# A post-norm transformer block with two attentions: the first attention's scores moved from two steps ahead to three, its exponentials to the end of ScalarE's step, its projections to other steps

## The chip, the cores and the metric

The kernel runs on one core of a Trainium2 chip. Its engines work at the same time and meet through semaphores: TensorE (PE in the profile; its weight loads are PEld), VectorE (DVE), ScalarE (ACT), GpSimd (POOL) and SyncE (SP), which here issues the transfers. The metric is the device time of one execution in microseconds (us). The kernel before takes 3639.32 us, the median of three runs (3637.88 to 3642.22).

## The reference

x is 8 sequences of 256 rows of 128 numbers. The first half of the block is an attention of 64 heads of 64 numbers in 8 groups, with a sliding window of 128 and one "sink" logit for each head, then a layer norm; the second half is six layers of local attention (16 heads, window 32) and a feed-forward, each with a residual, then a layer norm. The change touches the first attention alone:

```python
G = H // HK                                     # 64 heads, 8 key heads: 8 heads share one k and v
q = (x @ Wq.T + bq).reshape(B, S, H, HD).transpose(0, 2, 1, 3)
k = (x @ Wk.T + bk).reshape(B, S, HK, HD).transpose(0, 2, 1, 3)
v = (x @ Wv.T + bv).reshape(B, S, HK, HD).transpose(0, 2, 1, 3)
k = jnp.repeat(k, G, axis=1)
v = jnp.repeat(v, G, axis=1)
scores = jnp.einsum('bhqd,bhkd->bhqk', q, k) * scale
allowed = (qi >= kj) & (qi - kj < WINDOW)
scores = jnp.where(allowed[None, None], scores, neg)
logits = jnp.concatenate([scores, sink], axis=-1)
probs = jax.nn.softmax(logits, axis=-1)[..., :-1]
o = jnp.einsum('bhqk,bhkd->bhqd', probs, v)
return o.transpose(0, 2, 1, 3).reshape(B, S, H * HD) @ Wo.T + bo
...
x = _layernorm(x + _L0_attn_ref(x, ...), axis=-1)
x = _layernorm(x + _L0_ffn_ref(x, ...), axis=-1)
```

## The kernel before, in words

The program has two stages, the first attention and then the six layers, with a barrier between them. Nothing is scheduled by a planner: each engine has its own function, and the order of its work is written out by hand.

**The loops.** A batch is one sequence. A batch has 8 groups (one key head and its 8 query heads), so there are 64 groups. `all_batches` and `all_groups` unroll the first and the last group of a batch and loop over the others two at a time. A group is "first" (the very first), "head" (the first of another batch), "mid", "turn" (the last of a batch that has one behind it) or "last".

**The steps.** A group has 8 steps, i = 0 to 7. A step handles one item h: two heads (a pair of heads shares a 128-row q tile) and one of the two blocks of 128 query rows, t = h % 2. An even item sees 128 keys for each of its two heads, an odd item 256, so the odd items are twice as wide. Two steps, even and odd, make up one pair of heads; there are 4 pairs in a group and 256 in the stage.

**The stations of an item**, each in a ring of buffers:

- TensorE, `scores(h)`: q times k into bank `B_S[t]`, 256 or 512 columns (L1415).
- VectorE, in `att_dve`: for each head, mask, scale and running minimum into `s_m` and `row_min` (L463).
- ScalarE, `exponentials(h)`: the exponential of `s_m` into `p_e`, one instruction for each head (L506).
- TensorE, `tr(h)`: 2 or 4 transposes of `p_e` into bank `B_T[t]` (L1422).
- The copy of these to `p_t`: VectorE for even items (L474), ScalarE for odd ones (L522).
- TensorE, `pv(h)`: `p_t` times v, 65 columns, into bank `B_O` (L1442). An even item has 4 passes, an odd one 8.
- VectorE, once for each pair: denominator, reciprocal and `o_n` (L488, L492, L495).
- TensorE, two transposes of `o_n` (L439), which ScalarE copies to `o_t` (L535); these lie in `B_T[0]`, the bank of the even items' transposes.
- TensorE, the output projection of `o_t` with Wo, accumulated in bank `B_Y` (L447).

**The projections.** In between, TensorE makes the next q and k tiles from x and the weights, n = 0 the keys of a group and n = 1 to 4 its four q tiles, three matmuls each (L1326 to L1328). ScalarE copies them out with a bias, the keys in two halves of 64 partitions (L883), a q tile in one instruction (L888). The table `A_SIDE` names (step, n, ahead), where ahead is 1 for a tile of the next group; `A_TURN` is the same for a "turn" group, in which x of the next batch is also turned (`AX_AT`) and v projected (`AV_AT`). The layer norm of a batch lies in the next batch's "head" group, at the steps `AZ_AT`, `AS_AT` and `AN_AT` of VectorE.

**What sets the order.** `att_pe`, `att_dve` and `att_act` write out one step for TensorE, VectorE and ScalarE. They serve both attentions, and read `a.ahead` (how many steps ahead the scores run) and `a.ring` (how many buffers the exponentials have). The first attention has `A = Att("w_", GH, 2, 2)`, the second `B = Att("l_", LH, 3, 4)`. With ahead 2, TensorE's step i is: projection, scores(i+2), tr(i), pv(i-1), then the transposes of `o_n` in an odd step or the output projection in an even one; ScalarE's step i begins (behind the projection's copy) with the exponentials of i+1. With ahead over 2, an even step of TensorE has pv(i-1) ahead of tr(i), and ScalarE's step ends with the exponentials of i+ahead-1.

Three waits matter below. `tr(i)` of an even step waits until `o_t` of the pair before has been copied out of the shared bank (`a.o_sb`). `pv` of an even item waits until `o_n` of the pair before has been computed out of `B_O` (`a.o`). In ScalarE, a q tile's copy waits for the scores that used its buffer last (`A.scores`).

## Time and profile before

| | us |
|---|---|
| median of the runs (3) | 3639.32 |
| the profiled execution's own time | 3642.16 |
| its span, first to last instruction | 3640.2 |
| TensorE busy in the span | 3385.2 (93%) |
| ScalarE | 2708.4 (74%) |
| VectorE | 2477.2 (68%) |
| GpSimd | 1786.8 (49%) |

The page cuts the span into 40 slices of 91 us; a digit is the busy share in tenths. The first attention fills slices 1 to 13:

```profile
PE   7999999999999699998999999999999999999996
PEld 6888888888888488877887878887887778887885
DVE  4666666566665577777777767776778767777775
ACT  5676766766766588887878878877788877887874
POOL 0000000000000577777677767776777777777672
PEclk9999999999999699999999999999999999999998
```

A busy share of TensorE is not its share of peak: the ends of its matmuls are modelled and reach past the start of the next one. How long a piece of its work takes is therefore read here from start to start. A start is a time of the trace; the number behind it is a duration.

### The profile page before, as it was taken

How to read it: one execution, taken by the hardware profiler on the slowest of the kernel's cores; microseconds unless marked ns; L12 is line 12 of the kernel's file. 1: busy time of each engine (PE TensorE's matmuls, PEld its weight loads, DVE VectorE, ACT ScalarE, POOL GpSimd, SP SyncE). 2: the span in 40 equal slices, each digit the busy share in tenths (PEclk: the TensorE clock that was granted, in tenths of full speed). 3: DMA queues.
4: the chain of work that ended last, by engine and by line, in shares of the span. 5: the costliest groups of instructions: out<-in, count | busy, mean ns of one | idle time of the engine just before them, and what ended most of it. 6: DMA issues, size and time to landing. Idle time of an engine off the chain costs nothing.

```text
span 3640.2 us, 93225 instructions
## 1 busy us (share of the span) xinstructions
PE 3385.2 (93%) x23496; PEld 2876.3 (79%) x23496; DVE 2477.2 (68%) x8983; ACT 2708.4 (74%) x6677; POOL 1786.8 (49%) x2082
## 2 busy tenths in 40 slices
PE   7999999999999699998999999999999999999996
PEld 6888888888888488877887878887887778887885
DVE  4666666566665577777777767776778767777775
ACT  5676766766766588887878878877788877887874
POOL 0000000000000577777677767776777777777672
PEclk9999999999999699999999999999999999999998
DMA  3001000010101000000000000000000000000000
GB/s 106 36 37 40 37 38 37 37 38 37 40 37 57 19 5 5 3 11 26 4 4 8 28 8 4 8 28 7 3 3 11 25 8 4 8 28 7 4 4 15
DMA packets 62375, 78.95 MB, mean 22 GB/s; under 512 B 30070, under 2 KB 41972, under 8 KB 60916
## 3 DMA queue, kind: packets, MB, share of 16 engines
q1 hardware_dynamic: 61940, 74.13, 5.9%
q8 instruction: 153, 2.51, 0.3%
q14 instruction: 282, 2.31, 0.2%
HBM read 24.85 MB, written 1.05 MB: 7 GB/s over the span
## 4 chain that ended last, share of the span: by engine, by line
PE 63%; issue 10%; POOL 9%; ACT 8%; DVE 7%; ACTq 1%; DMA 1%; DVEq 0%; POOLq 0%; SPq 0%
PE bank L1442 9%; PE bank L1415 9%; PE bank L1516 7%; PE bank L447 6%; PE bank L1499 5%; PE bank L1422 5%; PE bank L1326 4%; PE bank L1328 4%; PE bank L1327 4%; POOL r_s L770 3%; PE bank L1507 3%; PE bank L1491 3%; PE bank L439 3%; POOL rinv L772 2%; PE bank L1536 2%
## 5 line engine op out<-in xcount | busy, mean ns | idle before, releaser
L506 ACT ACTIVATE p_e<-s_m,row_min 128x128 f32<-128x128 f32 (+2 forms) x2560 | 954.3, 425 | 7.3 <-DVE row_min L463 2.9
L463 DVE CUSTOM_DVE_ANT_0 s_m<-bank,mask_l,q_neg 128x128 f32<-128x128 f32 (+1 forms) x1536 | 498.2, 361 | 376.3 <-PE bank L1499 352.3
L522 ACT ACTIVATE p_t<-bank 128x256 f32<-128x256 f32 (+2 forms) x1024 | 462.7, 452 | 353.4 <-PE bank L1422 244.5
L1516 PEld LDWEIGHTS bank<-v_both,p_t 128*128 128x128 f32 x4608 | 597.3, 192 | 119.2 <-ACT p_t L522 77.4
L772 POOL TENSOR_TENSOR rinv<-sfl,neg_half 128x8 f32<-128x8 f32 x384 | 682.8, 1778 | 0.0
L1516 PE MATMUL bank<-v_both,p_t 128*128 128x65 f32 x4608 | 613.6, 269 | 49.9 <-ACT p_t L522 38.6
L463 DVE CUSTOM_DVE_ANT_0 s_m<-bank,mask_w,sink_g 128x128 f32<-128x128 f32 (+1 forms) x1024 | 387.6, 415 | 398.0 <-PE bank L1415 396.7
L545 POOL TENSOR_TENSOR row_sink<-row_min,rows_b 128x4 f32<-128x4 f32 x256 | 50.9, 199 | 1075.0 <-DVE row_min L463 1075.0
L770 POOL TENSOR_TENSOR r_s<-turns 128x512 f32<-128x512 f32 x384 | 518.5, 1350 | 30.7
L1499 PE MATMUL bank<-f_arena 128*128 128x256 f32 (+1 forms) x1536 | 510.2, 414 | 14.1 <-issue 13.5
L1415 PE MATMUL bank<-turns 128*128 128x256 f32 (+1 forms) x1024 | 414.2, 486 | 0.2 <-issue 0.2
L1172 DVE TENSOR_TENSOR turns<-qk_raw,cos_s 128x512 f32<-128x512 f32 x384 | 313.0, 815 | 138.3 <-ACT qk_raw L936 98.0
L1442 PE MATMUL bank<-v_both,p_t 128*128 (+1 forms) x3072 | 400.0, 266 | 0.1
L1442 PEld LDWEIGHTS bank<-v_both,p_t 128*128 128x128 f32 x3072 | 383.2, 192 | 0.3 <-issue 0.3
L1507 PE MATMUL bank<-ident,p_e 128*128 128x128 f32 x2304 | 380.2, 274 | 0.0
L1326 PE MATMUL bank<-wr_arena,xt_lo 128*128 128x512 f32 x576 | 348.2, 605 | 23.0 <-ACT qk_raw L936 17.3
L768 POOL TENSOR_SCALAR sfl<-ssum 128x8 f32<-128x8 f32 x384 | 107.3, 280 | 485.3 <-DVE ssum L1183 459.6
L1422 PEld LDWEIGHTS bank<-ident,p_e 128*128 128x128 f32 x1536 | 187.0, 140 | 190.8 <-issue 138.6
L1179 DVE TENSOR_TENSOR turns<-qk_raw,sin_s 128x512 f32<-128x512 f32 x384 | 305.7, 796 | 0.0
L495 DVE TENSOR_TENSOR o_n<-bank,row_inv 128x256 f32<-128x256 f32 x640 | 271.7, 425 | 23.7 <-DVE row_inv L492 1.9
L1507 PEld LDWEIGHTS bank<-ident,p_e 128*128 128x128 f32 x2304 | 280.0, 150 | 0.7 <-issue 0.2
L957 ACT ACTIVATE f_arena<-bank 64x512 f32<-64x512 f32 x384 | 225.0, 586 | 62.4 <-PE bank L1491 60.2
(153 smaller groups left out, 6943.2 us busy)
## 6 DMA issues: line engine op xcount, KB each, us to landing
w_stage<-wr_arena SPq DMA_DIRECT2D x40, 384.0 KB, 2.6
raw<-in_wqkv SPq DMA_DIRECT2D x7, 1536.0 KB, 6.1
w_stage<-wr_arena SPq DMA_DIRECT2D x40, 256.0 KB, 2.3
w_stage<-wg_arena SPq DMA_DIRECT2D x24, 384.0 KB, 2.6
w_stage<-wg_arena SPq DMA_DIRECT2D x24, 256.0 KB, 2.3
wo_l<-in_wo_l SPq DMA_DIRECT2D x12, 256.0 KB, 3.1
f_in<-x_cur SPq DMA_DIRECT2D x24, 128.0 KB
f_in<-x_cur SPq DMA_DIRECT2D x24, 127.0 KB
```

What stands on the lines that cost most here:

```text
L463: nc.vector.tensor_tensor_reduce(out=s_m[:, h % a.ring, e * w:(e + 1) * w], in0=bank[B_S[t]][:, e * w:(e + 1) * w], in1=mask, scale=scale( ...
L506: last = nc.scalar.activation(p_e[:, h % a.ring, o:o + w], s_m[:, h % a.ring, e * w:(e + 1) * w], ACT.Exp, bias=row_min[:, c:c + 1], scale ...
L522: nc.scalar.activation(p_t[:, t, 0:2 * (pad + w)].rearrange("p (e n) -> p e n", e=2)[:, :, 0:w], bank[B_T[t]][:, 0:2 * (pad + w)].rearrang ...
L770: nc.gpsimd.tensor_tensor(r_s[:, buf, :], r_a[:, buf, :], r_b[:, buf, :], ALU.add).then_inc(lp_rot.sem, 1)
L772: nc.gpsimd.tensor_tensor(rinv[:, buf, :], sfl[:, buf, :], neg_half[:, 0:HC], ALU.pow).then_inc(lp_inv.sem, 1)
L1326: nc.tensor.matmul(dst, lhs[1], rhs[0], start=True, stop=False)
L1415: return nc.tensor.matmul(bank[B_S[t]][:, 0:2 * w].rearrange("p (e n) -> p e n", e=2), q_c[:, p % 2, t * P:(t + 1) * P], k_c[:, (odd + ahe ...
L1422: last = nc.tensor.transpose(bank[B_T[t]][:, k * P:(k + 1) * P], p_e[:, t, k * P:(k + 1) * P], ident[:, :])
L1442: last = nc.tensor.matmul(o_ps(e, t), p_t[:, t, c:c + P], values(h, k), start=(k == 0), stop=(k == t))
L1499: return nc.tensor.matmul(bank[B_S[t]][:, 0:2 * (hi - lo)].rearrange("p (e n) -> p e n", e=2), qt_l[:, p, t * P:(t + 1) * P], kt_l[:, p, : ...
L1507: last = nc.tensor.transpose(bank[B_T[t]][:, o:o + P], p_e[:, h % B.ring, c:c + P], ident[:, :])
L1516: last = nc.tensor.matmul(o_ps(e, t), p_t[:, t, c:c + P], v_l[:, t - k, 2 * p + e, :], start=(k == 0), stop=(k == t))
```

## The change

The first attention gets the settings that the second has, ahead 3 and ring 4. By that, TensorE's scores run three steps ahead, its even steps have pv(i-1) ahead of tr(i), and ScalarE's exponentials come last in a step, for item i+2. The tables of the projections and of the side work get other steps. A projection of pair 2 is made in step -1 of the very first group. VectorE's copy of the sink values (`set_sinks`), two copies for each group before, is one, in step 5. `tr` takes its source from the ring of four.

```diff
--- before.py
+++ after.py
@@ -171,7 +171,7 @@
         split_hi, split_lo = sig("split_hi"), sig("split_lo")
         staged_a = sig("staged_a", 16)
         staged_b = sig("staged_b", 16)
-        sink_set = sig("sink_set", 2)
+        sink_set = sig("sink_set", 1)
         xin_ready, xbo_ready = sig("xin_ready", 1), sig("xbo_ready", 1)
         xt_ps, xt_hi_done, xt_lo_done = sig("xt_ps", 1, 1), sig("xt_hi_done", 1), sig("xt_lo_done", 1)
 
@@ -207,7 +207,7 @@
                 self.o_sb = sig(n + "o_sb", h, 1)
                 self.y = sig(n + "y", h, 2)
 
-        A = Att("w_", GH, 2, 2)
+        A = Att("w_", GH, 3, 4)
         B = Att("l_", LH, 3, 4)
 
         la = sig("la", 16 * 2)
@@ -320,10 +320,10 @@
 
 
 
-        A_SIDE = ((0, 3, 0), (2, 4, 0), (3, 0, 1), (4, 1, 1), (6, 2, 1))
-        A_TURN = ((0, 3, 0), (2, 4, 0), (4, 0, 1), (5, 1, 1), (6, 2, 1))
-        AX_AT, AV_AT = 3, (5, 7)
-        AZ_AT, AS_AT, AN_AT = 3, 4, 6
+        A_SIDE = ((0, 4, 0), (1, 0, 1), (3, 1, 1), (5, 2, 1), (7, 3, 1))
+        A_TURN = ((0, 4, 0), (3, 0, 1), (4, 1, 1), (5, 2, 1), (7, 3, 1))
+        AX_AT, AV_AT = 1, (5, 7)
+        AZ_AT, AS_AT, AN_AT = 3, 4, 7
 
         def all_batches(eng, batch):
 
@@ -343,6 +343,8 @@
 
         def a_side(i, kind):
 
+            if i == -1:
+                return [(3, 0)]
             return [(n, ahead) for step, n, ahead in (A_TURN if kind == "turn" else A_SIDE)
                     if step == i and not (ahead and kind == "last")]
 
@@ -1073,12 +1075,11 @@
                 nc.vector.tensor_tensor(v_a[:, par, t, :, 0:HD], bank[B_R][:, :].rearrange("p (g d) -> p g d", d=HD),
                                         bv_b[:, :].rearrange("p (g d) -> p g d", d=HD), ALU.add).then_inc(v_done.sem, 1)
 
-            def set_sinks(part, it, g):
-
-                lo, hi = ((0, 2), (2, GH))[part]
-                dve.wait_ge(A.masked.sem, A.masked.after(it, -2 * GH + 4 if part == 0 else 0))
-                nc.vector.tensor_copy(sink_g[:, lo:hi], sink_n[:, bass.ds(g * GH + lo, hi - lo)]).then_inc(sink_set.sem, 1)
-                dve.wait_ge(sink_set.sem, sink_set.after(it, part + 1))
+            def set_sinks(it, g):
+
+                dve.wait_ge(A.masked.sem, A.masked.after(it, 0))
+                nc.vector.tensor_copy(sink_g[:, :], sink_n[:, bass.ds(g * GH, GH)]).then_inc(sink_set.sem, 1)
+                dve.wait_ge(sink_set.sem, sink_set.after(it, 1))
 
             def residual_a(b):
                 dve.wait_ge(A.y.sem, A.y.after(b * KV + (KV - 1), GP))
@@ -1103,10 +1104,8 @@
                     it = b * KV + g
 
                     def side(i):
-                        if i == 0:
-                            set_sinks(1, it, g)
-                        if i == 4 and kind != "last":
-                            set_sinks(0, it + 1, 0 if kind == "turn" else g + 1)
+                        if i == 5 and kind != "last":
+                            set_sinks(it + 1, 0 if kind == "turn" else g + 1)
                         if kind == "turn":
                             if i == AX_AT:
                                 keep_xt(b + 1)
@@ -1128,7 +1127,7 @@
             keep_xt(0)
             for t in range(TT):
                 keep_v(0, 0, t)
-            set_sinks(0, 0, 0)
+            set_sinks(0, 0)
             all_batches(dve, batch)
             residual_a(NB - 1)
             statistics_a(NB - 1)
@@ -1420,7 +1419,7 @@
                         t = h % 2
                         for k in range(2 * t + 2):
                             last = nc.tensor.transpose(bank[B_T[t]][:, k * P:(k + 1) * P],
-                                                       p_e[:, t, k * P:(k + 1) * P], ident[:, :])
+                                                       p_e[:, h % A.ring, k * P:(k + 1) * P], ident[:, :])
                         return last
 
                     def values(h, k):
```

The order of TensorE's instructions in a mid group of the kernel before, from the end of an odd step over the even one behind it (L1442 is pv, L439 the transposes of `o_n`, L1326 to L1328 a projection, L1415 scores, L1422 tr, L447 the output projection):

```order
L1442 MATMUL bank<-v_both,p_t 128x65 x2
L439 MATMUL bank<-ident,o_n 128x128 x2
L1382 REGISTER_ALU
L1326 MATMUL bank<-xt_hi,w_stage 128x256
L1327 MATMUL bank<-xt_hi,w_stage 128x256
L1328 MATMUL bank<-xt_lo,w_stage 128x256
L419 REGISTER_ALU
L1415 MATMUL bank<-turns 128x256
L425 REGISTER_ALU
L1422 MATMUL bank<-ident,p_e 128x128 x2
L1442 MATMUL bank<-v_both,p_t 128x65 x4
L447 ISA
```

An even step of the changed kernel and the beginning of the odd one behind it (L1414 is scores, L1441 pv, L1421 tr, L449 the output projection, L1325 to L1327 a projection):

```order
L1414 MATMUL bank<-turns 128x512
L1441 MATMUL bank<-v_both,p_t 128x65 x4
L427 REGISTER_ALU
L1421 MATMUL bank<-ident,p_e 128x128 x2
L449 ISA
L449 MATMUL bank<-f_arena,o_t 128x128 x2
L1381 REGISTER_ALU
L1325 MATMUL bank<-xt_hi,w_stage 128x256
L1326 MATMUL bank<-xt_hi,w_stage 128x256
L1327 MATMUL bank<-xt_lo,w_stage 128x256
L421 REGISTER_ALU
L1414 MATMUL bank<-turns 128x256
```

In the even step the scores are now the wide ones and stand straight ahead of the wide pv; the two transposes of the even item have moved from ahead of that pv to behind it, ahead of the output projection. The projection has moved from behind L439 to behind L449.

ScalarE, around the copy of the keys in a mid group. Before (L883 the copy, L506 exponentials, L522 `p_t`, L535 `o_t`, L529 the sinks' exponential):

```order
L883 ACTIVATE turns<-bank,cols_c 64x256
L504 REGISTER_ALU
L506 ACTIVATE p_e<-s_m,row_min 128x128
L504 REGISTER_ALU
L506 ACTIVATE p_e<-s_m,row_min 128x128
L520 REGISTER_ALU
L522 ACTIVATE p_t<-bank 128x512
L535 ACTIVATE o_t<-bank 128x256
```

And in the changed kernel (L885 the copy, L524 `p_t`, L537 `o_t`, L508 exponentials):

```order
L885 ACTIVATE turns<-bank,cols_c 64x256
L522 REGISTER_ALU
L523 REGISTER_ALU
L524 ACTIVATE p_t<-bank 128x512
L535 REGISTER_ALU
L537 ACTIVATE o_t<-bank 128x256
L503 REGISTER_ALU
L506 REGISTER_ALU
L508 ACTIVATE p_e<-s_m,row_min 128x256
```

Between the keys' copy and the copy of `o_t` there were two exponentials and `p_t`; now there is `p_t` alone.

## Rows read from the trace of the kernel before

**Rows 1.** Windows: stretch, length, busy us by engine (count), clock, DMA.

```profile
200.00:300.00 100.00, 99.11 (x718) 82.83 (x717) 59.61 (x282) 70.51 (x193) 4.58 (x23) 1.00 0.10 40
```

**Rows 2.** Groups of lines, 90 to 1130: busy, mean ns, idle before.

```profile
L1422 PE MATMUL bank<-ident,p_e 128*128 128x128 f32 x1386 | 228.0, 273 | 6.4 <-ACT o_t L535 0.6
```

**Rows 3.** Timeline, one pair and a projection: start us, duration us, engine.

```profile
411.24 0.38 PE L1422 MATMUL bank<-ident,p_e 128*128 128x128 f32 x2
...
411.46 1.00 PE L1442 MATMUL bank<-v_both,p_t 128*128 x8
...
412.30 0.66 PE L447 MATMUL bank<-f_arena,o_t 128*128 x4
...
412.80 1.02 PE L1415 MATMUL bank<-turns 128*128 128x512 f32 x2
...
413.23 0.14 PEld L1422 LDWEIGHTS bank<-ident,p_e 128*128 128x128 f32 x1 [0.24 <-issue]
413.66 0.60 PE L1422 MATMUL bank<-ident,p_e 128*128 128x128 f32 x4
...
414.49 0.39 PE L439 MATMUL bank<-ident,o_n 128*128 128x128 f32 x2
...
415.07 0.59 PE L1415 MATMUL bank<-turns 128*128 128x256 f32 x2
...
415.50 0.38 PE L1422 MATMUL bank<-ident,p_e 128*128 128x128 f32 x2
...
416.56 0.66 PE L447 MATMUL bank<-f_arena,o_t 128*128 x4
...
416.98 0.36 PE L1326 MATMUL bank<-xt_hi,w_stage 128*128 128x256 f32 x1
...
417.41 1.02 PE L1415 MATMUL bank<-turns 128*128 128x512 f32 x2
```

**Rows 4.** Timeline of a step 4, ScalarE and TensorE.

```profile
399.95 0.95 ACT L883 ACTIVATE turns<-bank,cols_c 64x256 f32<-64x256 f32 x2 [0.91 <-PE bank L1328]
...
401.93 0.60 PE L1415 MATMUL bank<-turns 128*128 128x256 f32 x2
...
402.14 0.38 ACT L535 ACTIVATE o_t<-bank 128x256 f32<-128x256 f32 x1
...
402.66 0.41 PE L1422 MATMUL bank<-ident,p_e 128*128 128x128 f32 x2
```

**Rows 5.** Timeline of the second stage, TensorE and one copy.

```profile
2003.57 0.39 PE L439 MATMUL bank<-ident,o_n 128*128 128x128 f32 x2
...
2003.79 0.70 PE L1499 MATMUL bank<-f_arena 128*128 128x320 f32 x2
...
2005.74 1.00 PE L1516 MATMUL bank<-v_both,p_t 128*128 128x65 f32 x8
...
2006.57 0.39 PE L1507 MATMUL bank<-ident,p_e 128*128 128x128 f32 x2
...
2006.80 0.61 PE L447 MATMUL bank<-wo_l,o_t 128*128 128x128 f32 x4
2007.08 0.38 ACT L522 ACTIVATE p_t<-bank 128x256 f32<-128x256 f32 x1 [0.39 <-PE bank L1507]
...
2007.25 0.60 PE L1499 MATMUL bank<-f_arena 128*128 128x256 f32 x2
```

**Rows 6.** Timeline of VectorE in the first stage.

```profile
412.23 0.42 DVE L474 COPY p_t<-bank 128x256 f32<-128x256 f32 x1
...
413.00 0.42 DVE L495 TENSOR_TENSOR o_n<-bank,row_inv 128x256 f32<-128x256 f32 x1
...
414.05 0.48 DVE L463 CUSTOM_DVE_ANT_0 s_m<-bank,mask_w,sink_g 128x256 f32<-128x256 f32 x1 [0.62 <-PE bank L1415]
...
414.86 0.09 DVE L463 DVE_READ_ACCUMULATOR2_ANT row_min<- 128x1 f32 x1
```

**Rows 7.** Timeline of the second stage, one pv.

```profile
1378.40 0.41 PE L1516 MATMUL bank<-v_both,p_t 128*128 128x65 f32 x2 [0.44 <-DVE o_n L495]
```

## The prediction

> **What bounds the kernel now.** I read the page's slices first, then the windows of the first stage, then the timeline of single pairs. The change touches the first attention alone, slices 1 to 13. There TensorE is busy for 99.11 of 100 us at a granted clock of 1.00, ScalarE for 70.51, VectorE for 59.61 [rows 1]. So the stage is bound by TensorE, and only two things can change its time: TensorE standing still, and TensorE needing other time for the same matmuls in another order. The busy share shows neither, since the modelled end of a matmul covers the start of the next one, so I read starts. In a pair without trouble each piece follows the one before: tr at 411.24, pv 411.46, output projection 412.30, wide scores 412.80, tr 413.66, the transposes of `o_n` 414.49, and behind them and a projection narrow scores at 415.07, the next tr at 415.50 [rows 3]. That pair takes 4.26 us.
>
> TensorE does stand still in one place, ahead of tr. Over 1040 us that line has 6.4 us of idle time [rows 2]. One case is in the rows: narrow scores start at 401.93 and tr at 402.66, 0.73 us later [rows 4], where 0.43 is usual (415.07 to 415.50, [rows 3]). The excess is 0.30, of which only 402.66 - (401.93 + 0.60) = 0.13 shows as idle. So there are 6.4/0.13 = 49 cases in the 58 groups of that window (1040 us at about 18 us a group), 54 in all 64. The cause stands in ScalarE's rows: the step before had the keys' copy, 0.95 us from 399.95, then two exponentials and `p_t`, so that `o_t` was copied at 402.14 and done at 402.52, and tr(4), whose bank it reads, starts 0.14 behind that [rows 4]. 54 of 64 is what "the groups with the keys in step 3" would give: a turn group has them in step 4.
>
> **Part 1, the stall.** In the changed kernel the exponentials stand behind `o_t` in ScalarE, and an even tr comes later in TensorE's step: behind 0.86 of wide scores (412.80 to 413.66, [rows 3]) and 0.83 of pv (2005.74 to 2006.57, [rows 5]), where it had 0.43 of narrow scores ahead of it. Count from T0, the start of the even step's scores. The transposes of `o_n` end at T0, so `o_t` is asked for then and takes 0.38; `p_t` of the odd item, given out a pv and two transposes (0.39 + 0.22) earlier, holds it until about T0 + 0.3, so it is done by T0 + 0.8 in any case, and tr is due at T0 + 1.69. The stall goes with over 0.7 us to spare: 54 x 0.30 = **-16.2 us**. What is late next is part 3.
>
> **Part 2, the order on TensorE.** The second stage already runs in the new order, so its starts give the price. There a wide pv takes 2005.74 to 2006.57 = 0.83, two transposes behind it 0.23, the output projection behind these 2006.80 to 2007.25 = 0.45 [rows 5]. In the old order they take 0.22 (tr), 0.84 (pv) and 0.50 (output projection) [rows 3]. The sum is 1.51 instead of 1.56: the 0.05 lies in the output projection, which is dearer straight behind the short passes of pv than behind transposes.
>
> The projection moves from behind the `o_n` transposes to behind the output projection. Old: 414.49 to 415.07 = 0.58 for transposes and projection. New: transposes with scores behind them 2003.57 to 2003.79 = 0.22 [rows 5], the projection 416.98 to 417.41 = 0.43 [rows 3], and an output projection with a projection behind it is 416.56 to 416.98 = 0.42 instead of 412.30 to 412.80 = 0.50, 0.08 less [rows 3]. That is 0.57, so 0.01 less. The fifth projection of a group stands in an odd step now and in an even one then; it costs 0.85 - 0.50 = 0.35 now [rows 3] and 0.36 after, so nothing.
>
> A new pair is then 4.26 - 0.05 - 0.01 = 4.20 us, and 256 pairs give **-15.4 us**. From below this term is 0: if the first pass behind the transposes is cheap for a reason of the second stage. From above it is 256 x 0.08 = -20, with the rounding of the starts.
>
> The row on which it rests says that weight loads run under matmuls: a load for a tr starts at 413.23, in the middle of the wide scores of 412.80 to 413.66, and tr starts right then [rows 3]. The Trainium skill, "TensorE: Matmul & The Clock Gate", section "The mechanism", says that a load "overlaps with in-flight MATMULs only when row_grp differs". These matmuls fill all rows, so by that rule no load would be hidden, and no order would save any of it; by the trace it isn't so.
>
> **Part 3, the new wait.** pv of the even item waits for `o_n`. In the old order pv of the odd item, on which `o_n` rests, was followed by output projection, wide scores and tr before that point. Now VectorE has to copy `p_t` of the even item first, and that hangs on tr, which is later. From T0: tr(e) ends at 0.86 + 0.83 + 0.23 = 1.92. VectorE's masks are through earlier: they start 0.39 behind the end of the scores (413.66 [rows 3] to 414.05) and take 414.86 - 414.05 = 0.81 [rows 6], so 2.06. A copy starts 0.28 behind the end of a tr (2006.80 to 2007.08, [rows 5]): 2.20. From the copy's start to that of `o_n` it is 0.77 (412.23 to 413.00), and `o_n` takes 0.42 [rows 6]: 3.39. TensorE goes on 0.14 behind such a release [rows 4]: **3.53**. TensorE gets there at 1.92 + 0.37 (output projection) + 0.43 (projection) + 0.43 (scores) + 0.44 (four transposes at 0.11) = **3.59**. So there are 0.06 us to spare, no more. The bound above: if the copy starts 0.39 behind tr, as the masks do behind scores, `o_n` is 0.05 late; with half a handoff (0.07) more between the copy and `o_n`, 0.12. That would be 256 x 0.12 = +31 us. Below nothing is excluded, since a wait doesn't save time. I take the value of the nearest row, 0.28, that is no wait in a usual pair, and **+2 us** for odd ones (a turn group's step 1 has no projection in front of pv: 0.43 less, 0.22 more for turning x, so 0.15 late, 7 times; head groups have VectorE's layer norm work).
>
> **Parts at nothing.** ScalarE's other wait, pv of the odd item for `p_t`: tr(o) ends at 3.59, the copy runs 3.87 to 4.47, pv is due at 4.20 + 0.86 = 5.06: 0.6 hides it, also in the pair with the keys' copy, which ends at 2.72 + 0.2 + 0.95 = 3.87. The exponentials of item i+2 end 1.5 us into the next pair and are wanted about 1.6 us later. ScalarE's work in a pair is about 70.51% of 4.26, 3.0 us, of 4.20. The copy of a q tile in step 0 waits for scores(3), 0.86 longer; ScalarE is busy with exponentials until then. `set_sinks` loses one of two small copies, VectorE has time. SyncE's loads of `w_stage` follow the projections: the second half is asked for behind n = 4, step 0 now instead of 2, and used in step 5 instead of 6: 5 steps of 2.1 us against a transfer of about 3. The very first group has its pair-2 tile a step earlier: within 1 us either way. The six layers keep their order.
>
> **Sum.** -16.2 - 15.4 + 2 = -29.6, against the profiled execution's 3642.2 us (span 3640.2): 3612.6. The median of the runs is 2.8 lower, 3639.3 - 29.6 = **3610**.
>
> **The rivals.**
> - *Only one of the two gains comes.* Either the output projection stays at 0.50 in this stage, or the keys' copy makes TensorE stand in another place. Against it: 0.8 us to spare in part 1, and rows that show the new order in this very kernel. -16 + 2 gives 3625.
> - *`o_n` is late by the bound*, 0.12 us in each pair: -31.6 + 31 gives 3639, no change. For it: only 0.06 to spare. Against it: all its terms are measured, if one of them on another engine.
> - *`o_n` is late by far more* (the slower side). Place: pv of each even item. In the second stage one such pv stood for 0.44 us [rows 7]. If VectorE took the `p_t` copy so late that each pair paid this, 256 x 0.44 = +113, and 3639 - 32 + 113 = 3720. It is slower than before from 0.12 us a pair on, by over 0.2% from 0.15 on.
> - *No load is hidden in the new order*: if weights are loaded only between matmuls, each piece costs the same wherever it stands, part 2 is 0, and 3639.3 - 16.2 + 2 = 3625. Against it stands the load at 413.23 [rows 3]. This is the rule named in part 2.
>
> **Chances.** Forecast (gain of 22 to 38 us) 0.74; one gain alone 0.10; no hidden load 0.03; the bound of `o_n` 0.08; much later `o_n` 0.04; more gain than 38, 0.01. A measurement of this kernel tells about 0.2%, 7.3 us, from no change. Faster: 0.74 + 0.10 + 0.03 + 0.01, rounded to 0.88; same 0.08; slower 0.04. The range holds the likeliest case, 3601 to 3617, and the one-gain case, up to 3630: 3601 to 3630.
>
> **What would show it.** Right: no idle time ahead of tr beyond 1 us; output projection to the next piece 0.45 or, ahead of a projection, 0.37; pairs of 4.20 us and mid groups shorter by about 0.5; the matmuls that zero `B_Y`, one a batch, about 3.9 us (8 x 0.48) closer together; the second stage with the same length. Wrong: waits of pv on `o_n` in the list of waits (if 200 or more, the second or third rival), an output projection of 0.50 ahead of scores (the first), or TensorE waiting for `p_t` or `p_e`.

## The result, and the profile after

The changed kernel takes 3616.61 us, the median of four runs (3614.66 to 3618.04), against 3639.44 before: a ratio of 0.9933, 95% interval 0.9917 to 0.9949. That is 22.8 us less, where 29.6 were forecast. The profiled execution took 3618.04 us with a span of 3615.9, 24.3 less than the span before. In a later series of runs, with a second trace, it was 3616.76 against 3641.92 (0.9931, 0.9913 to 0.9948), 25.2 less.

On the page of the changed kernel TensorE is busy for 3363.4 us, 21.8 less than before, with the same 23496 instructions. That says little by itself, as busy times of matmuls overlap. The better view is the timeline. One pair of the changed kernel, TensorE first, then VectorE (start us, duration us; L1414 is scores, L1441 pv, L1421 tr, L449 the output projection, L1325 a projection, L476 `p_t`, L497 `o_n`):

```profile
201.88 1.02 PE L1414 MATMUL bank<-turns 128*128 128x512 f32 x2
202.74 1.00 PE L1441 MATMUL bank<-v_both,p_t 128*128 x8
203.58 0.39 PE L1421 MATMUL bank<-ident,p_e 128*128 128x128 f32 x2
203.81 0.61 PE L449 MATMUL bank<-f_arena,o_t 128*128 x4
204.17 0.36 PE L1325 MATMUL bank<-xt_hi,w_stage 128*128 128x256 f32 x1
...
205.48 0.56 PE L1441 MATMUL bank<-v_both,p_t 128*128 x4
...
206.09 1.02 PE L1414 MATMUL bank<-turns 128*128 128x512 f32 x2
...
204.01 0.42 DVE L476 COPY p_t<-bank 128x256 f32<-128x256 f32 x1
...
204.75 0.42 DVE L497 TENSOR_TENSOR o_n<-bank,row_inv 128x256 f32<-128x256 f32 x1
```

From wide scores to wide scores it is 206.09 - 201.88 = 4.21 us, where a pair took 4.26 [rows 3]. The output projection, now behind tr, takes 203.81 to 204.17 = 0.36 ahead of a projection; before it took 0.42 there [rows 3]. tr(e) ends at 203.81, VectorE's copy starts at 204.01, `o_n` ends at 204.75 + 0.42 = 205.17, and pv starts at 205.48, 0.31 later.

The group of tr in the same window as [rows 2], and the line on `o_n` in the list of waits from 60 to 1160 us (us in total, times, longest):

```profile
L1421 PE MATMUL bank<-ident,p_e 128*128 128x128 f32 x1415 | 233.1, 274 | 0.0
```

```profile
PE bank L1441 <- DVE o_n L497: 0.5, 1, 0.5
```

The idle time ahead of tr is gone, from 6.4 us to 0.0, and pairs are shorter: both gains came. The list names a single wait of pv for `o_n`, but ahead of the weight loads of pv it says only "issue"; what these wait for is read from their starts, in the section on the room of `o_n` below. What came back otherwise is seen from batch to batch. Each batch has one matmul that zeroes `B_Y`; three of them in a row, in the timeline (start, duration):

```profile
184.31 0.28 PE L1397 MATMUL bank<-zero_b 1*128 1x256 bf16 x1
...
324.38 0.28 PE L1397 MATMUL bank<-zero_b 1*128 1x256 bf16 x1
...
470.19 0.28 PE L1397 MATMUL bank<-zero_b 1*128 1x256 bf16 x1
```

The distances are 140.07 and 145.81 us. In the kernel before, the five undisturbed distances in its first trace are 143.36 to 143.68, mean 143.54; here they are 139.97 to 140.07, mean 140.04, so 3.50 less a batch. But the batch loop jumps back twice (between batches 2 and 3, and 4 and 5), and these two distances are 145.80 and 144.67 here against 145.58 and 145.87 before: of the 7.0 us that those two batches should have gained, only 1.0 is left. One jump in the timeline of TensorE:

```profile
455.33 0.39 PE L441 MATMUL bank<-ident,o_n 128*128 128x128 f32 x2
...
458.22 0.57 PE L1325 MATMUL bank<-xt_hi,w_stage 128*128 128x256 f32 x1 [2.50 <-issue]
...
459.02 1.91 PE L1414 MATMUL bank<-turns 128*128 128x512 f32 x2
...
460.72 1.59 PE L1441 MATMUL bank<-v_both,p_t 128*128 128x65 f32 x7
```

TensorE stands from 455.72 to 458.22 and waits for nothing that the profile shows ("issue"). Then everything takes double: wide scores 459.02 to 460.72 = 1.70 us where 0.86 is usual. The windows behind each of the two jumps (stretch, length, busy us of PE, PEld, DVE, ACT, POOL, granted clock, DMA share, GB/s) show why:

```profile
458.00:465.00 7.00, 6.78 (x26) 5.66 (x27) 1.99 (x8) 1.74 (x6) 0.20 (x1) 0.53 0.16 62
743.00:750.00 7.00, 5.69 (x29) 4.56 (x29) 2.04 (x9) 1.89 (x6) 0.20 (x1) 0.76 0.16 62
```

The granted clock is 0.53 and 0.76 of full speed on average behind the two jumps: TensorE was at 1.2 instead of 2.4 GHz for part of them.

The prediction also named the second stage as a sign. From the start of the last output projection of the first attention to the end of the span it takes 2452.4 and 2454.1 us in the two traces of before, 2449.3 and 2447.6 in those of after. All thirteen traces lie between 2447.6 and 2456.3, in no order that follows the first stage, so the second stage is the same as far as these traces tell.

### The profile page after: what moved, and what is told of

It reads as the page before. It is cut to its first block, busy times and chain, and to the rows that moved or that the text cites. A ratio compares the mean times of both kernels' runs of the same rounds, so it can differ in the third digit from the quotient of the medians.

```text
span 3615.9 us, 93109 instructions
## 1 busy us (share of the span) xinstructions
PE 3363.4 (93%) x23496; PEld 2887.9 (80%) x23496; DVE 2453.4 (68%) x8919; ACT 2716.2 (75%) x6677; POOL 1790.8 (50%) x2082
## 4 chain that ended last, share of the span: by engine, by line
PE 63%; issue 10%; POOL 9%; ACT 8%; DVE 7%; DMA 1%; ACTq 1%; DVEq 0%; POOLq 0%; SPq 0%
PE bank L1414 9%; PE bank L1441 9%; PE bank L1515 7%; PE bank L449 6%; PE bank L1498 5%; PE bank L1421 5%; PE bank L1325 4%; PE bank L1327 4%; PE bank L1326 4%; POOL r_s L772 3%; PE bank L1506 3%; PE bank L1490 3%; PE bank L441 3%; POOL rinv L774 2%; PE bank L1535 2%
## 5 line engine op out<-in xcount | busy, mean ns | idle before, releaser
L508 ACT ACTIVATE p_e<-s_m,row_min 128x128 f32<-128x128 f32 (+2 forms) x2560 | 953.8, 424 | 4.7 <-DVE row_min L465 2.9
L1515 PEld LDWEIGHTS bank<-v_both,p_t 128*128 128x128 f32 x4608 | 596.2, 192 | 119.1 <-ACT p_t L524 77.7
L524 ACT ACTIVATE p_t<-bank 128x256 f32<-128x256 f32 (+2 forms) x1024 | 463.4, 453 | 171.1 <-PE bank L1506 98.7
L1441 PEld LDWEIGHTS bank<-v_both,p_t 128*128 128x128 f32 x3072 | 404.4, 192 | 126.4 <-issue 83.3
L1414 PE MATMUL bank<-turns 128*128 128x256 f32 (+1 forms) x1024 | 416.4, 488 | 0.0
L1441 PE MATMUL bank<-v_both,p_t 128*128 (+1 forms) x3072 | 403.4, 268 | 1.5 <-DVE o_n L497 1.4
L1325 PE MATMUL bank<-wr_arena,xt_lo 128*128 128x512 f32 x576 | 346.6, 602 | 23.4 <-ACT qk_raw L938 17.4
L497 DVE TENSOR_TENSOR o_n<-bank,row_inv 128x256 f32<-128x256 f32 x640 | 271.6, 424 | 22.1
L1506 PEld LDWEIGHTS bank<-ident,p_e 128*128 128x128 f32 x2304 | 279.7, 150 | 0.5
L938 ACT ACTIVATE qk_raw<-bank 128x512 f32<-128x512 f32 x384 | 228.8, 596 | 57.5 <-PE bank L1327 53.7
```

The source lines that it names most:

```text
L508: last = nc.scalar.activation(p_e[:, h % a.ring, o:o + w], s_m[:, h % a.ring, e * w:(e + 1) * w], ACT.Exp, bias=row_min[:, c:c + 1], scale ...
L524: nc.scalar.activation(p_t[:, t, 0:2 * (pad + w)].rearrange("p (e n) -> p e n", e=2)[:, :, 0:w], bank[B_T[t]][:, 0:2 * (pad + w)].rearrang ...
L1325: nc.tensor.matmul(dst, lhs[1], rhs[0], start=True, stop=False)
L1414: return nc.tensor.matmul(bank[B_S[t]][:, 0:2 * w].rearrange("p (e n) -> p e n", e=2), q_c[:, p % 2, t * P:(t + 1) * P], k_c[:, (odd + ahe ...
L1441: last = nc.tensor.matmul(o_ps(e, t), p_t[:, t, c:c + P], values(h, k), start=(k == 0), stop=(k == t))
L1506: last = nc.tensor.transpose(bank[B_T[t]][:, o:o + P], p_e[:, h % B.ring, c:c + P], ident[:, :])
```

## The experiments

Where a length of the stage is given, it is counted in the trace of the run from the start of the first scores to the start of the last output projection of the first attention: 1153.0 us for the kernel before and 1132.7 for the changed one. Ratios are against the kernel before as measured in the same series, with 95% intervals. A kernel and one of another series are best compared by these ratios or by the stage.

| kernel | time us | ratio | stage us |
|---|---|---|---|
| changed, second trace | 3616.76 | 0.9931 (0.9913 to 0.9948) | 1130.0 |
| before, second trace | 3643.33 | 1.0004 (0.9994 to 1.0013) | 1156.4 |
| changed, batch loop written out | 3611.16 | 0.9915 (0.9902 to 0.9929) | 1122.6 |
| the same again | 3609.90 | 0.9909 (0.9893 to 0.9926) | 1122.8 |
| before, batch loop written out | 3636.50 | 0.9991 (0.9982 to 1.0) | 1148.2 |
| before, keys in step 4 | 3630.64 | 0.9968 (0.9956 to 0.998) | 1140.9 |
| changed, tr ahead of pv | 3623.26 | 0.9949 (0.9936 to 0.9963) | 1140.4 |
| changed, exponentials first | 3654.62 | 1.003 (1.002 to 1.0039) | 1165.0 |
| changed, projections in even steps | 3670.31 | 1.0077 (1.0061 to 1.0094) | 1181.3 |
| changed, one small copy more | 3622.97 | 0.994 (0.9924 to 0.9957) | 1136.6 |
| changed, three small copies more | 3657.99 | 1.004 (1.0026 to 1.0054) | 1171.7 |

### The stall alone: keys in step 4 of the old kernel

```diff
-        A_SIDE = ((0, 3, 0), (2, 4, 0), (3, 0, 1), (4, 1, 1), (6, 2, 1))
+        A_SIDE = ((0, 3, 0), (2, 4, 0), (4, 0, 1), (5, 1, 1), (6, 2, 1))
```

> The kernel before, with the projection of the keys in step 4 and that of the first query tile in step 5 of every group, as its turn groups have them; ahead 2, ring 2, exponentials first. Theory A (the old stall ahead of tr is made by the keys' copy standing in an odd step, ahead of two exponentials, p_t and o_t): the stall of 0.30 us goes in mid and head groups, mid groups 17.45 instead of 17.74 us, 3639.4 - 54 x 0.30 = 3623. Theory B (the stall needs the exponentials to stand last): it stays or moves to another tr, 3639.

It took 3630.64 us, 0.9968. The group of tr in the window of [rows 2], of this kernel:

```profile
L1422 PE MATMUL bank<-ident,p_e 128*128 128x128 f32 x1402 | 229.6, 273 | 0.0
```

The idle time ahead of tr is gone, with ahead 2, ring 2 and the exponentials first as they were. An undisturbed batch takes 141.36 to 141.57 us instead of 143.54, 2.05 less; eight are 16.4 us, where the forecast has 16.2. But it is made up otherwise. A mid group went from 17.74 to 17.41, 0.33 to 0.34 less in each of 48, and a head group stayed at 17.8. In the kernel before, the starts of tr show why: 49 of them had idle time ahead, one in each of the 48 mid groups and one in the last group, none in a head group, with 0.14 us each. The stage as a whole lost only 12.1, because the two distances with the jump stayed at 145.61 and 145.88: here too the clock fell behind both jumps, 3.4 us each. Theory A of the stall holds for the mid groups: it is made by the keys' copy in an odd step, not by the depth of the pipeline. Two steps in a table bring about half of the change's gain.

### The order alone: tr ahead of pv again

```diff
-                if a.ahead > 2 and i % 2 == 0:
+                if a is B and i % 2 == 0:
                     att_values(pe, a, it, i - 1, there, pv)
...
-                if a.ahead == 2 or i % 2 == 1:
+                if a is A or i % 2 == 1:
                     att_values(pe, a, it, i - 1, there, pv)
```

> The changed kernel, but in an even step of the first attention TensorE does tr(i) ahead of pv(i-1) again; scores three ahead, exponentials last, all tables as changed. Theory A (half of the gain is the price of the output projection straight behind pv, 0.50 instead of 0.45 us): output projection 0.50 again, pairs 0.05 longer, 3616.6 + 256 x 0.05 = 3629. Theory B (the order is worth nothing, the gain is all from the stall): 3617.

It took 3623.26 us; the gain over the kernel before was 18.0 in that series, 5 to 7 less than the changed kernel's in its two. TensorE's timeline of one even step, wide scores, tr, pv, output projection, projection:

```profile
305.22 1.02 PE L1414 MATMUL bank<-turns 128*128 128x512 f32 x2
306.08 0.38 PE L1421 MATMUL bank<-ident,p_e 128*128 128x128 f32 x2
306.30 1.00 PE L1441 MATMUL bank<-v_both,p_t 128*128 128x65 f32 x8
307.14 0.66 PE L449 MATMUL bank<-f_arena,o_t 128*128 128x128 f32 x4
307.56 0.36 PE L1325 MATMUL bank<-xt_hi,w_stage 128*128 128x256 f32 x1
```

tr takes 0.22, pv 0.84, and the output projection straight behind pv 307.14 to 307.56 = 0.42 ahead of a projection, where the changed kernel has 0.36. Pairs are 4.26 us again, and an undisturbed batch takes 141.26 instead of 140.04, 1.2 more: 9.8 us in eight. The forecast of the order was 0.05 x 256 = 13; three quarters of it are seen. The rest is missing mainly in the pair with the keys' copy, which takes 4.26 in this order and 4.25 in the changed one: there the changed kernel loses 0.04 again, by `o_n` (see the section on its room). The rule of the Trainium skill that a weight load "overlaps with in-flight MATMULs only when row_grp differs" ("TensorE: Matmul & The Clock Gate", "The mechanism") would, taken by itself, have left the order without effect; this run and the load in the middle of the scores [rows 3] speak against it for these matmuls. The same section also lets a load run ahead where it targets "the background weight buffer". Early loads as at 413.23 fit that, but which buffer a load targets is in no trace.

### Exponentials first again, on the changed kernel

```diff
-                if a.ahead == 2:
-                    exponentials(act, a, it, i + 1, there, spans)
+                if a is A:
+                    exponentials(act, a, it, i + 2, there, spans)
...
-                if a.ahead > 2:
+                if a is B:
                     exponentials(act, a, it, i + a.ahead - 1, there, spans)
```

> The changed kernel, but ScalarE does the exponentials of item i+2 at the beginning of its step (behind the projection's copy), not at its end. Theory A (they have to stand last, because pv of the odd item waits for p_t): behind the keys' copy, 0.95 us, come now two exponentials, 0.9, then p_t, so p_t is ready about 0.35 us late in the pair with the keys, and in the other pairs just in time: 64 x 0.35 = 22 us more, 3639. Theory B (ScalarE has room, the place doesn't matter): 3617.

It took 3654.62 us, slower than the kernel before. ScalarE and TensorE around the keys' copy (L885 the copy, L508 exponentials, L524 `p_t`):

```profile
219.93 0.95 ACT L885 ACTIVATE turns<-bank,cols_c 64x256 f32<-64x256 f32 x2 [0.72 <-PE bank L1327]
...
220.90 0.91 ACT L508 ACTIVATE p_e<-s_m,row_min 128x256 f32<-128x256 f32 x2
...
221.15 1.02 PE L1414 MATMUL bank<-turns 128*128 128x512 f32 x2
221.84 0.60 ACT L524 ACTIVATE p_t<-bank 128x512 f32<-128x512 f32 x1
...
222.49 0.77 PE L1441 MATMUL bank<-v_both,p_t 128*128 x5 [0.31 <-ACT p_t L524]
...
225.94 1.02 PE L1414 MATMUL bank<-turns 128*128 128x512 f32 x2
```

The copy ends at 220.88, two exponentials end at 221.81, `p_t` at 222.44, and pv starts at 222.49 instead of 221.15 + 0.86 = 222.01: 0.48 late, where 0.35 was expected. From wide scores to wide scores that is 225.94 - 221.15 = 4.79 us instead of 4.21, 0.58 more: the wait, and 0.1 for the pv itself, which takes 0.94 instead of 0.84. The other pairs of a mid group take what they took but for a few. So the exponentials have to stand last, as theory A said; the stage is 32 us longer for it, not 22.

### Projections in even steps

```diff
-        A_SIDE = ((0, 4, 0), (1, 0, 1), (3, 1, 1), (5, 2, 1), (7, 3, 1))
+        A_SIDE = ((0, 4, 0), (2, 0, 1), (4, 1, 1), (6, 2, 1), (7, 3, 1))
```

> The changed kernel with the projections of mid and head groups in steps 0, 2, 4, 6, 7 instead of 0, 1, 3, 5, 7, the same tiles in the same order. Then three of four pairs have no projection between tr(e) and pv(e). Theory A (pv of the even item has only 0.16 us to spare: it starts 0.305 behind the end of o_n, where a released one needs 0.147): that point comes 0.35 earlier, so 0.19 late in 3 pairs of 56 groups, +32 us, about 3649, and the list of waits shows pv waiting for o_n. Theory B (the steps of the projections don't matter): 3617.

It took 3670.31 us, 0.77% slower than the kernel before. TensorE and VectorE in an odd step without a projection:

```profile
303.51 0.60 PE L1421 MATMUL bank<-ident,p_e 128*128 128x128 f32 x4
303.57 0.42 DVE L497 TENSOR_TENSOR o_n<-bank,row_inv 128x256 f32<-128x256 f32 x1
...
304.14 0.63 PE L1441 MATMUL bank<-v_both,p_t 128*128 x4
...
304.61 0.39 PE L441 MATMUL bank<-ident,o_n 128*128 128x128 f32 x2
```

Narrow scores are followed by tr at 303.51, whose four transposes end at 303.95; pv could start there. `o_n` ends at 303.57 + 0.42 = 303.99, and pv starts 0.15 behind it, at 304.14, so 0.19 late, just as expected. It then takes 0.47 instead of 0.39, so the wait costs 0.27 us in all: pairs take 4.48. The stage is 48.6 us longer than in the changed kernel, where 32 were expected; the 0.08 behind each wait, which was left out, makes 13 of the rest. The list of waits names almost none of this as `o_n`, only "issue" on PEld: it took the starts to see it. The new tables are a condition of the gain.

### How much room `o_n` has

```diff
                     if sink:
+                        for k in range(3):
+                            nc.vector.tensor_copy(spare[:, 4 * k:4 * k + 4], neg_half[:, 0:4])
                         den = row_den[:, cols].unsqueeze(2)
```

With one more copy (range(1)):

> The changed kernel with one more small copy (128x4) on VectorE between p_t and the denominator, once in each pair of the first attention. It makes o_n later by about 0.1 us; 0.16 are to spare. Theory A: 3617, pv of the even item starts 0.2 behind o_n instead of 0.305. Theory B (o_n already sets the pace in some way that the starts don't show): 3617 + 256 x 0.1 = 3642.

With three:

> The same with three such copies, o_n later by about 0.3 us. Theory A (the wait decides from 0.16 us on): 0.14 late in each pair, 256 x 0.14 = 36, about 3652, with pv waiting for o_n. Theory B (VectorE has room enough, as its 68% say): 3617.

VectorE and the pv of the kernel with three:

```profile
301.51 0.31 DVE L490 COPY spare<-neg_half 128x4 f32<-128x4 f32 x3
...
302.13 0.42 DVE L500 TENSOR_TENSOR o_n<-bank,row_inv 128x256 f32<-128x256 f32 x1
...
302.70 0.63 PE L1444 MATMUL bank<-v_both,p_t 128*128 x4
```

`o_n` ends at 302.55 and pv starts 0.15 behind it: the wait decides. The stage is 39 us longer than in the changed kernel, 36 were expected. With one copy the stage is 4 us longer, and an undisturbed batch takes 140.66 to 140.89 us, 0.8 more. That isn't spread over all pairs: a usual pair stays at 4.21, while the pair with the keys' copy goes from 4.25 to 4.33 and that in step 1 of a turn group from 4.12 to 4.19, by all that the copy delays `o_n`.

The starts of pv don't show why, those of its weight loads do. First the pair with the keys' copy in the changed kernel, then the pair behind it, then the released pv of the kernel with projections in even steps (`o_n` and the first load of pv):

```profile
213.53 0.42 DVE L497 TENSOR_TENSOR o_n<-bank,row_inv 128x256 f32<-128x256 f32 x1
214.20 0.19 PEld L1441 LDWEIGHTS bank<-v_both,p_t 128*128 128x128 f32 x1
...
217.79 0.42 DVE L497 TENSOR_TENSOR o_n<-bank,row_inv 128x256 f32<-128x256 f32 x1
218.41 0.53 PEld L1441 LDWEIGHTS bank<-v_both,p_t 128*128 128x128 f32 x4
...
304.11 0.52 PEld L1441 LDWEIGHTS bank<-v_both,p_t 128*128 128x128 f32 x4 [0.24 <-issue]
```

The load comes 0.20 us behind the end of `o_n` (218.21) in the usual pair, and 0.12 where it waited (303.99 to 304.11). So a usual pair has 0.08 to spare, not 0.16, and one copy more leaves 0.01. In the pair with the keys' copy the load comes 0.25 behind `o_n` (213.95), and it stays at 0.25 in the kernels with one copy more, with three, and with projections in even steps, while in the other pairs the distance falls to 0.13 or 0.12. A distance that doesn't change when `o_n` does is a wait: in this pair there is nothing to spare, and it costs 0.04 us already in the changed kernel. What makes it 0.25 there is one register instruction (L1441) of TensorE's sequencer, which stands between the wait and the load in all 48 of these pairs and in no other.

### The jump of the batch loop

```diff
             batch(0, 0, True, False)
-            with eng.Fori(0, NB // 2 - 1) as n:
+            for n in range(NB // 2 - 1):
                 batch(n * 2 + 1, 1, False, False)
```

> The changed kernel with its loop over batches written out, so that no engine jumps back between batches 2 and 3 and between 4 and 5. In the changed kernel the two intervals with that jump are 145.80 and 144.67 us between the zeroing matmuls, the other five 140.0. Theory A (the missing part of the forecast gain is lost at these two jumps: TensorE stands 2.5 to 2.7 us, and the granted clock falls to a half for 6.8 and 3.4 us behind): all intervals 140.0, no clock below 1.00 between 60 and 1150 us, and 10.4 us less than the changed kernel, about 3606. Theory B (written-out code has to be brought in all the same, and the stops only move): within 2 us of 3616.6.

> The kernel before with its loop over batches written out. There the two intervals with the jump are 145.58 and 145.87 us against 143.54, and the clock stays at 1.00. Theory A: all intervals 143.5, so about 4.3 us less, 3635, and the distance to the changed kernel with the loop written out is 28 to 30 us, as forecast for the change itself. Theory B: no change, 3639, and the distance stays 23.

The changed kernel with the loop written out has all seven distances at 139.94 to 140.26 us. The windows in which the two jumps had been (columns as above):

```profile
440.00:470.00 30.00, 30.00 (x216) 25.50 (x214) 19.20 (x87) 21.22 (x58) 3.28 (x11) 1.00 0.12 45
...
740.00:775.00 35.00, 35.00 (x259) 30.05 (x258) 22.18 (x106) 25.29 (x69) 3.73 (x13) 1.00 0.10 40
```

The clock stays at 1.00 and TensorE has no gap. The stage takes 1122.6 us, 10.1 less than in the changed kernel's first trace (10.4 expected). In the kernel before, the distances become 143.30 to 143.93 and the stage 1148.2, 4.8 less (4.3 expected). Without jumps, the distance between the two kernels is 25.6 us in the stage and 25.3 in time; 28 to 30 were expected, and the rest is told below with the first group and the turn groups. Theory B, that written-out code stops elsewhere, falls.

Was it the changed kernel that brought the fall of the clock, or chance? Two more traces:

> The kernel before once more, for a second trace. In the first one TensorE stood 2.24 and 2.47 us (start to start) at the two jumps of the batch loop and the granted clock stayed at 1.00. Theory A (the fall of the clock belongs to kernels that stand longer there, as the changed one with 2.78 and 3.02 us): again no fall, intervals with the jump about 2.2 us over the others. Theory C (whether the clock falls behind such a stop differs from execution to execution, and it is the stop itself that invites it): a fall behind at least one of them in this trace, with an interval 4 us or more over the others.

> The changed kernel once more. Theory A: stops of 2.7 to 3.0 us and a fall of the clock behind both, 5.8 and 4.6 us over the other intervals. Theory C: stops as before, the falls other than in the first trace in number or length.

In its second trace the kernel before had the fall too, behind its second jump. TensorE's timeline there, and the window from 758 to 765 us:

```profile
755.35 0.39 PE L439 MATMUL bank<-ident,o_n 128*128 128x128 f32 x2
757.95 0.57 PE L1326 MATMUL bank<-xt_hi,w_stage 128*128 128x256 f32 x1 [2.22 <-issue]
...
760.03 1.81 PE L1442 MATMUL bank<-v_both,p_t 128*128 128x65 f32 x8
761.64 1.16 PE L447 MATMUL bank<-f_arena,o_t 128*128 128x128 f32 x4
...
758.00:765.00 7.00, 7.00 (x27) 5.57 (x27) 2.16 (x10) 2.06 (x6) 0.00 (x0) 0.53 0.02 6
```

TensorE stands 2.49 us, counted from the start of the second of the two transposes to the projection, and the wide pv behind it took 760.03 to 761.64 = 1.61 instead of 0.84; the clock is 0.53 in that window. The four traces give this, with stands counted in the same way:

| | stand at the jumps, start to start, us | clock at a half for, us | distance over the others, us |
|---|---|---|---|
| before | 2.24, 2.47 | 0, 0 | 2.0, 2.3 |
| before, second | 2.16, 2.49 | 0, 6.8 | 2.1, 5.5 |
| changed | 2.78, 3.02 | 6.8, 3.4 | 5.8, 4.6 |
| changed, second | 3.04, 3.05 | 3.4, 0 | 4.7, 3.0 |

So theory A, that the changed kernel always falls and the one before never does, is wrong; theory C fits. The stand itself is longer in all four jumps of the changed kernel, by about 0.6 us each. That isn't a property of the depth: with the keys in step 4 the old kernel stands 2.62 and 2.90 us, and the changed one with projections in even steps 2.56 and 2.54. The fall of the clock comes in some executions of either, of differing length. With the traces of the other experiments it is 3 of 6 jumps with the scores two ahead and 11 of 14 with three, still too few to say whether the changed kernel invites it more. On average over these traces a jump cost 3.0 us before and 4.5 after, 3.1 us more for the two.

> The changed kernel with the batch loop written out, beside the changed kernel on one chip. If the stops and falls of the clock cost 10.4 us in the changed kernel and nothing takes their place: 8 to 11 us faster than the changed kernel of this call. If the first measurement of it was a matter of the chip: within 3 us.

In that series the kernel with the loop written out took 3609.90 us and the changed kernel 3616.76, 6.9 less, a little under the 8 to 11 expected; the intervals of their ratios overlap (0.9893 to 0.9926 and 0.9913 to 0.9948). The stage of its trace is 7.2 us shorter than that of the changed kernel's second trace, and 9.9 shorter than that of the first. In both series it had the lowest median.

What TensorE stands for can be narrowed down from the list of transfers, which names queues that move instructions. The changed kernel from 452 to 463 us, around its first jump (transfers, MB, share):

```profile
q8 instruction: 3, 0.05, 1.9%
q14 instruction: 6, 0.05, 1.4%
```

At each of the jumps looked at (two in the changed kernel, one in the old) nine or ten such transfers come within 11 us, where the kernel with the loop written out has 4 in the 30 us from 440 to 470. From 220 to 297 us, where only the group loop jumps back, there are none, and a pair with that jump takes about 0.03 us more than one without (4.60 against 4.57). So code is being brought in around the stand. Which engine each transfer serves is not in the record, so that TensorE stands for its code is likely, not shown.

## Why the prediction was right, and where it was off

**The bound**: right. TensorE set the time of the stage, and only its standing still and the order of its pieces counted.

**The stall, -16.2 us**: right in place and cause; the size is right by luck. The idle time ahead of tr went from 6.4 to 0.0 us, and the same stall removed in the old kernel by two steps of a table gave 16.4 us of undisturbed batches. But the 54 x 0.30 of the prediction is really 48 x 0.34. The window of [rows 2] holds 44 cases of 0.14 us, not 49 of 0.13, and the count for the whole stage is 49, not 54, since head groups have none although their keys are in step 3 too. And removing a case gave back 0.34 us, not the 0.30 by which tr started late. The two errors cancel.

**The order on TensorE, -15.4 us**: the mechanism was right, the size a third too large. A usual pair went from 4.26 to 4.21, as forecast to a hundredth (4.20). But the pair with the keys' copy takes 4.25, not 4.21, in each of the 48 mid groups (2 us), because its weight load waits for `o_n`, and a turn group together with the head group behind it became shorter by 0.46 us instead of 0.8 (2.4 us in seven). A mid group went from 17.74 to 17.24 us, 0.50 less where 0.54 was forecast. With eight batches at 3.50 instead of 3.95 us the two parts together brought 28 us instead of 31.6.

**The wait for `o_n`, +2 us**: the timetable gave pv at 3.59 and `o_n` released at 3.53. In the trace of after they are 205.48 - 201.88 = 3.60 and 205.17 + 0.15 - 201.88 = 3.44. By the starts of pv the spare time was 0.16, not 0.06; by the weight load, which has to come first and which the timetable left out, it was 0.08 in a usual pair and nothing in the pair with the keys' copy. The term that was mis-sized is the start of VectorE's copy behind tr: 0.20 us, where 0.28 had been taken from a copy on ScalarE; the copy and the way to `o_n` also took 0.74 instead of 0.77. The wait in the turn group's step 1 came as foreseen, 7 times; that in the keys' pair, 2 us in all, was not foreseen and stands in the part on the order above. The named danger was real: the even-step kernel and the three small copies both brought it on, at 49 and 39 us. The rival in which pv waits 0.44 each time overstated it, and its price could be had by moving three projections one step.

**Parts at nothing**: ScalarE's and SyncE's cover held. Two did not.
- The very first group was to stay within 1 us either way. From the first scores to the first zeroing matmul it was 8.75 us and is 10.50, 1.75 more, in both traces of after. Part of that is work moved ahead of that matmul (a narrow scores and a projection, 0.87); of the rest, 0.9, the larger share is again a pv that waits for `o_n`: in a step without a projection ahead of it, its four transposes before are through at 42.48 + 0.44 = 42.92 us, and it starts at 43.55, with 0.48 us idle that the profile puts down to `o_n`. Both stand in the sum below, since the last stretch behind the last zeroing matmul is counted with its 3.6 us less.
- The jumps of the batch loop were in no term. The trace of before showed them: two idle times of TensorE, 1.96 and 2.20 us, with no releaser. They were taken as the same before and after. They are 0.6 us longer each, and the fall of the clock behind them took more: 3.1 us on average, 6.0 in the first pair of traces. How much it is depends on which executions were traced.

**The sum again**, as an average over two traces of each kernel: 7 x -3.50 = -24.5 for the distances, -3.6 behind the last one, +1.75 in the first group, +3.1 at the jumps, together -23.3. The stage went from 1154.7 to 1131.3 us, -23.4, and the runs give 22.8 and 25.2 in the two series. Against the -31.6 of the two gains, 8.4 us came back (3.5 in the batches, 1.75 in the first group, 3.1 at the jumps), where the prediction allowed 2 for odd groups and had the order at 15.4 instead of about 12. The size of the order, that allowance, and the first group and the jumps counted at nothing, are the steps that missed.

**The rivals**: "only one gain" would have been 3625, and the order has its own run. "`o_n` late by the bound" and "by far more" did not come. "No hidden load" fell with the order run.

## What to carry to other kernels

When the bound engine is full, look at the starts of its pieces, not at its busy share: which piece stands behind which changed its time by 0.05 us, 256 times, and half of the gain of a deeper pipeline was one copy of 0.95 us in the wrong step. A reordering moves deadlines as well as work: compute the next wait's spare time term by term from rows of the same engine before trusting it, and include the weight load, because here 0.2 us decided between 0.7% faster and 0.8% slower. Ask what each jump back of a long loop costs; where the program can be longer, writing it out took 7 to 10 us from this stage in the traces.

## What the runs showed of the hardware that was not expected

At the jump back of the batch loop, whose body is two batches, each with its first and last group written out and a loop over the six between, TensorE stands 2.16 to 3.05 us from start to start, waiting for nothing that the profile shows; with the loop written out no such gap is in the stage, in two kernels and three traces, and at the jumps of the short group loop there is none either. No run tried what it waits for. The Trainium skill ("Advanced Engine Details and Errata", "ISA Cache") tells of an instruction cache of few lines for each engine; code to be brought in again would fit the stand and the nine or ten instruction transfers around it, but that it is TensorE's code no run here shows.

Behind such a stand the granted clock fell from 1.00 to a half at four of the eight jumps in the four traces above (0, 1, 2 and 1 times), for 3.4 or 6.8 us, with the same code before it. A stand of 2.16 and one of 3.05 us passed without a fall.

A pv that had to wait cost 0.08 to 0.1 us more than its wait: in the kernel with projections in even steps its first two passes start 0.13 to 0.16 us apart where an unhindered one's start 0.06 apart. Its first weight load starts 0.03 us ahead of its first pass (304.11 and 304.14), where the load of an unhindered one starts 0.11 ahead (218.41, with pv at 218.52).
